# Four graph layers on one core: spare matmuls in the filling and the draining, earlier first weights, second layer's softmax in halves

## The diff under test

TensorE gets a new stage F, `spare`: pairs of matmuls of the identity with itself, 512 columns each, into a PSUM bank that is not in use. F stands 42 times in the order of the filling and 33 times in that of the draining, never in the loop. The attention vectors of the heads are loaded as one row and spread over the partitions by four matmuls into PSUM; the weights of the four heads come by one load each; the dot products of both run first on VectorE. The exponentials, sums and the division of the second layer's softmax go by halves. In the first and the last layer's attention the score columns are copied out of PSUM ahead of the rest. The orders of all engines are others.

```diff
@@ -35,27 +35,27 @@
 
 
 HEAD = {
-    "pe": "AAAAAAAAAAAAXAABABBBBABBBBAAXBABXAAAAAAAASBAACBBBCBABBCCAXBCACBBACBAAAACCAAACCAAC",
-    "dve": "SSAASXASAASAAAXAASAAAAABBSBABBAABBABSAASAABBAAABBABBBAAABAACBBBBBAABABACACBCCXAACBCCBAAABABABCAAABCCCACXBB",
-    "act": "ASAAXASAAXAASAAAAAAAAAASAASBABBBSBXABAABAAABBAAAAAABAAAABAAACABBBBCBAAAXBCBCAAAABBAAACAAABCCCAACCAAAACB",
-    "pool": "SAAAXXAAAAABBBAXBAAAACBAABABBCAAAXACA",
-    "sp": "SSABXXSSXXSXXABXCAX",
+    "pe": "SFFFFFFFFFFAFAFFFFFFFFFFFFFFFFAAFFFAFFAAAAAAAAFABBABBAFFFBBBFAAFBBBAFXAAAAAABAAFBBBBAABCACCCBCCBAAFBXABCBACABACACCXAAAACXFA",
+    "dve": "SSSAAASAASAAASAAAAAAABAABABBBABBSAAAAAAAABASABABABBBBABBCBBBABXASBACBCCAABCCCACBAXABBBABBACXAXBAABAABCCCAC",
+    "act": "ASAAASAAASASAAXAAAAAAAAXAASAXBBBABBABAABAAAAABAABAAAAAAABBABBAXBCBABCSCCAABAAAABCAAABBCCACBACCAAABAAACA",
+    "pool": "SAAAAAXAAABBABXBAAAABAAABCBCBAAAAAXCX",
+    "sp": "SSXSXSXSXXABXBAXCAX",
 }
 
 ORDER = {
-    "pe": "BABBDBCADBCDXCDBCBCACABCDBBDABDAACACACCAADAADCA",
-    "dve": "DCBABADBBDXBADDDBBDCCCCAACCBCAABBBDDABABDADABDACAABADCCCDCDBDA",
-    "act": "XBADBBCABDCBAACCBDABAADCABBADADCDAABCCCDAACAAAAAACBD",
-    "pool": "XACBBABBDCDAAAACA",
-    "sp": "BACXXD",
+    "pe": "BABBDCBADBCDCDBCBCACABDBCBDABDAACCAACCAADAAADCX",
+    "dve": "CDBBAABDBDBDADDBDBCCCCAAXCBACCABBDBDABABDADABDACABAADCDCCDBCDA",
+    "act": "BADCBBABDBCAACCBDABAADACBBADACADDABCCDAACCAAAAAABCXD",
+    "pool": "ABBCABBDXCDAAAAAC",
+    "sp": "BAXCDX",
 }
 
 TAIL = {
-    "pe": "BBBBADBCADBDBDCCACACDBCBBDADBAACACACAADCCAACDBBBDCBDBCDDCBCBCCDBBBCDCCDABCCCDDCDCCDCDDCCCDDCCDCCDCDDDDDDDDDD",
-    "dve": "DBBBBABADCADDDDBBDABCCCCACACACBBDBABDAADDBABADCABAACDCCDBCDDDCDBBBDBDABDDBDBCCCCCCCBDDBBDBCBBDBBCDCBCDCCDDDDDDDDDCDCCCCCCDDDDCDCCDCDCDDDDDDDDDDDDDDDDDD",
-    "act": "BBBADBBACDAACBCACDBADABBCDDAAADACABCADCCAAACAAABCBDDCBBDBCBCCBDDBCBCABDDCDCCDCBBCCDDCCDCDDCDDCCCCDDCCDDDDDDDDDD",
-    "pool": "BABACBBDDCAAAABCCBBCDBCDCDACDCDD",
-    "sp": "ABCBDCCDDD",
+    "pe": "BABBDCBACBCDDDBCBACADCBDABBACAABAADACCAACCDBCDFBBCDBCBDCDCBDCCBFDCDFBBBDFFFCCBCDCDFCFFFFCFFFDCCCDCCDDDCDFCCDFCCFFCDDFFDFDADDFFFFFFDDFDFFFFFDD",
+    "dve": "DCABBABDDBABDDBDBDCAACCCABACCACABBABADADABBDDCADBABCDCDCBDCDCDBBBDBDBDDDCDCBBCCCCCBDDDDBBBDCBBDCBBCBCDDCCDDDCCDDDCDCDCCACDCDDDCDCDCDCDDDDDDDDDDDDDDDDDD",
+    "act": "DBACBBABCDBAACCBADDAABDDAACAABBAABADAACCCDCACABACDBCDBBBBDCCCDBDBDCDBBCADDCCCCBBCCDCDCCDDCCDDDCCDCCDCDDDDDDDDDD",
+    "pool": "ABACBDBBCAAADABBACCBDCBDCCCDDCDD",
+    "sp": "CBDBCCDDAD",
 }
 
...
@@ -80,15 +80,16 @@
         yield from stage
 
 
-def pipeline(eng, key, groups, setup, x, a, b, c, d):
+def pipeline(eng, key, groups, setup, x, a, b, c, d, spare=None):
 
     end = groups - 1
+    fill = [{"F": spare(n, order[key].count("F"))} if spare else {} for n, order in enumerate((HEAD, TAIL))]
     take(HEAD[key], S=setup(), X=series(x(0, True), x(1), x(2), x(3)), A=series(a(0, True), a(1), a(2)),
-         B=series(b(0, True), b(1)), C=c(0, True))
+         B=series(b(0, True), b(1)), C=c(0, True), **fill[0])
     with eng.Fori(4, groups) as g:
         take(ORDER[key], X=x(g), A=a(g - 1), B=b(g - 2), C=c(g - 3), D=d(g - 4))
     take(TAIL[key], A=a(end), B=series(b(end - 1), b(end)), C=series(c(end - 2), c(end - 1), c(end)),
-         D=series(d(end - 3), d(end - 2), d(end - 1), d(end)))
+         D=series(d(end - 3), d(end - 2), d(end - 1), d(end)), **fill[1])
...
@@ -304,7 +306,7 @@
 
         raw_wh = work[:, late:late + 2048].rearrange("p (h c n) -> p h c n", h=H0, c=C)
         raw_wp = work[:, late:late + 2048].rearrange("p (k c n) -> p k c n", k=4, c=C)
-        raw_a = work[:, late + 2048:late + 4096].rearrange("p (h k n) -> p h k n", h=H0, k=2)
+        row_a = work[0:1, late + 2048:late + 4096].rearrange("p (h n) -> p h n", h=H0)
         raw_wf = work[:, late + 2048:late + 3072].rearrange("p (k c n) -> p k c n", k=2, c=C)
         raw_wm = work[:, late + 3072:late + 4096].rearrange("p (k c n) -> p k c n", k=2, c=C)
         assert late + 4096 <= WORK
@@ -314,6 +316,7 @@
         junk = [pt1[:, n // 2, n % 2 * D:n % 2 * D + D] for n in range(2 * T)]
 
         psum = ctx.enter_context(nc.psum_tensor("psum", [P, 8, 512], F32))
+        raw_a = psum[:, 2:2 + H0, :].rearrange("p h (k n) -> p h k n", k=2)
 
         def ring(name, i, uses):
...
@@ -427,9 +432,12 @@
         def _(sp):
             def setup():
 
-                sp.dma_start(raw_wh, io["w_heads"].rearrange("h (c p) n -> p h c n", p=P)).then_inc(raw_heads, 16)
-                yield
-                sp.dma_start(raw_a, io["a_heads"].rearrange("(a h) (k n) -> a h k n", a=1, k=2).broadcast_to([P, H0, 2, D])).then_inc(raw_att, 16)
+                sp.dma_start(row_a, io["a_heads"].rearrange("(a h) n -> a h n", a=1)).then_inc(raw_att, 16)
+                w_h = io["w_heads"].rearrange("h (c p) n -> p h c n", p=P)
+                for h in range(H0):
+                    sp.dma_start(raw_wh[:, h:h + 1], w_h[:, h:h + 1]).then_inc(raw_heads[h], 16)
+                    if h == 1:
+                        yield
                 yield
                 sp.dma_start(raw_wo, io["w_out"].rearrange("(k p) n -> p k n", p=P)).then_inc(raw_out, 16)
                 sp.dma_start(raw_ao, io["a_out"].rearrange("(a k n) -> a k n", a=1, k=2).broadcast_to([P, 2, D])).then_inc(raw_att2, 16)
...
@@ -536,7 +544,7 @@
 
             def rest(g, first=False):
 
-                pool.wait_ge(scores2_ready, g + 1)
+                pool.wait_ge(scores2_ready, T * g + T)
                 po.tensor_tensor(dg2[:, :, :], bc(col(g2[:, 1, :]), [P, T, NODES]),
                                  bc(eye2[:, :].rearrange("p (a n) -> p a n", a=1), [P, T, NODES]), ALU.mult).then_inc(diag2_ready, 1)
...
@@ -562,7 +570,9 @@
                                  ALU.add).then_inc(x1b_ready, 1)
                 yield
                 pool.wait_ge(s_sum_ready, g + 1)
-                po.tensor_tensor(sc, sc, bc(col(sden[:, 0, :]), [P, T * H1, NODES]), ALU.mult).then_inc(s_prob, 1)
+                for b in range(2):
+                    part = sc[:, 8 * b:8 * b + 8, :]
+                    po.tensor_tensor(part, part, bc(col(sden[:, 0, 8 * b:8 * b + 8]), [P, 8, NODES]), ALU.mult).then_inc(s_prob, 1)
                 yield
 
...
@@ -592,7 +603,8 @@
 
             def setup():
 
-                act.wait_ge(raw_heads, 16)
+                for loaded in raw_heads:
+                    act.wait_ge(loaded, 16)
                 sc_.activation(wh[0][:, :, :, :], raw_wh, ACT.Copy).then_inc(heads_rounded, 1)
                 yield
...
@@ -688,13 +700,12 @@
 
                 for t in range(T):
                     RB.arrived(act, g, t)
-                    RB.release(sc_.activation(wh2[:, t, :], RB.bank(t)[:, 0:D + 2], ACT.Copy), t)
-                    yield
-
-                RB.evacuated(act, g, 1)
-                sc_.activation(g2, wh2[:, :, D:D + 2].rearrange("p t k -> p k t"), ACT.Copy, scale=1.0 - SLOPE).then_inc(scores2_ready, 1)
-                yield
-                act.wait_ge(scores2_ready, g + 1)
+                    sc_.activation(g2[:, :, t], RB.bank(t)[:, D:D + 2], ACT.Copy, scale=1.0 - SLOPE).then_inc(scores2_ready, 1)
+                    if t == T - 1:
+                        yield
+                    RB.release(sc_.activation(wh2[:, t, :], RB.bank(t)[:, 0:D], ACT.Copy), t)
+                    yield
+                act.wait_ge(scores2_ready, T * g + T)
                 if not first:
                     act.wait_ge(x1_ready, g)
...
@@ -745,7 +756,7 @@
 
                 for b in range(2):
                     RC.evacuated(act, g, 4 + b)
-                sc_.activation(sc, sc, ACT.Exp, scale=DH ** -0.5).then_inc(s_exp, 1)
+                    sc_.activation(sc[:, 8 * b:8 * b + 8, :], sc[:, 8 * b:8 * b + 8, :], ACT.Exp, scale=DH ** -0.5).then_inc(s_exp, 1)
                 yield
                 yield
...
@@ -774,10 +785,10 @@
                 RD.release(sc_.activation(xt3[:, :, :].rearrange("p c n -> p (c n)"), RD.bank(4), ACT.Copy), 4)
                 yield
                 RD.arrived(act, g, 5)
-                RD.release(sc_.activation(h3[:, :, :], RD.bank(5)[:, 0:T * (D3 + 2)].rearrange("p (t n) -> p t n", t=T), ACT.Copy), 5)
-                yield
-                RD.evacuated(act, g, 5)
-                sc_.activation(g3, h3[:, :, D3:D3 + 2].rearrange("p t k -> p k t"), ACT.Copy, scale=1.0 - SLOPE3).then_inc(scores3_ready, 1)
+                own = RD.bank(5)[:, 0:T * (D3 + 2)].rearrange("p (t n) -> p t n", t=T)
+                sc_.activation(g3, own[:, :, D3:D3 + 2].rearrange("p t k -> p k t"), ACT.Copy, scale=1.0 - SLOPE3).then_inc(scores3_ready, 1)
+                yield
+                RD.release(sc_.activation(h3[:, :, :], own, ACT.Copy), 5)
                 yield
                 act.wait_ge(scores3_ready, g + 1)
...
@@ -796,15 +807,22 @@
             ch_s = Chain(dve, set_chain, 0)
             ch_s.start(0)
 
-            def dot_products(sem, pairs, slots):
```

(68 more changed lines are left out.)

## What the kernel has to compute

```python
def _gat_heads(x, adj, W, a):
    O = W.shape[-1]
    Wh = jnp.einsum('bnf,hfo->bhno', x, W)
    f1 = jnp.einsum('bhno,ho->bhn', Wh, a[:, :O])
    f2 = jnp.einsum('bhno,ho->bhn', Wh, a[:, O:])
    e = f1[:, :, :, None] + f2[:, :, None, :]
    e = jnp.where(e > 0, e, LEAKY_ALPHA * e)
    e = jnp.where(adj[None, None] > 0, e, NEG_INF)
    attn = jax.nn.softmax(e, axis=-1)
    return jnp.einsum('bhnm,bhmo->bhno', attn, Wh)
# first layer
h = jax.nn.elu(_gat_heads(x, adj, W_heads, a_heads))
h = jnp.transpose(h, (0, 2, 1, 3)).reshape(B, N, -1)
out = jax.nn.elu(_gat_heads(h, adj, W_out[None], a_out[None])[:, 0])
y = jnp.maximum(out @ w1 + b1, 0.0) @ w2 + b2 + out     # then normalized, gamma, beta
# second layer
scores = jnp.where(mask, -jnp.inf, jnp.einsum('bhqd,bhkd->bhqk', q, k) * scale)
out = jnp.einsum('bhqk,bhkd->bhqd', jax.nn.softmax(scores, axis=-1), v)
# third layer
out = deg[None, :, None] * (mi + b) + jnp.einsum('ij,bjo->bio', a, mj)
# around them
x = _layernorm(x + _L0_gnn_ref(...)); x = _layernorm(x + _L1_gnn_ref(...))
x = _layernorm(x + _L2_gnn_ref(...)); x = _layernorm(x + _L3_gnn_ref(...))
```

## The kernel as it stood

| | before |
|---|---|
| time, median of 3 (lowest to highest) | 1375.7 us (1373.8 to 1378.69) |
| the profiled execution, its own time | 1374.87 us |
| its span in the profile | 1373.1 us |
| mean granted TensorE clock | 0.973 |
| busy: TensorE, VectorE, ScalarE, GpSimd | 1243.5, 1113.6, 884.6, 559.4 us |
| load of `w_heads` (1024 KB), issue to landing | 5.7 us |
| load of `a_heads`, broadcast (1024 KB), issue to landing | 8.5 us |

### Its profile

The page is one execution under the profiler, slowest core; times in us unless marked ns, Lnnn a source line. Parts: engine busy times, 40 slices in busy tenths (PEclk is TensorE's granted clock), DMA queues, the critical chain, the costliest instruction groups (busy, mean ns, idle before and its releaser), DMA issues.

```text
span 1373.1 us, 39083 instructions
## 1 busy us (share of the span) xinstructions
PE 1243.5 (91%) x13632; PEld 1160.1 (84%) x13632; DVE 1113.6 (81%) x2780; ACT 884.6 (64%) x2695; POOL 559.4 (41%) x507
## 2 busy tenths in 40 slices
PE   1677999999999999999999999999999999999874
PEld 1566999998988999999889999989889999998863
DVE  4556788888888888889888888898888888897653
ACT  2435667666777676766776767667776766667431
POOL 3223444444444434444344444444444344443310
PEclk9979999999999999999999999999999999999965
DMA  6110111111111101010111110111111011100000
GB/s 197 54 32 20 37 36 33 32 40 35 34 42 42 42 27 42 31 42 27 42 42 42 31 38 31 42 31 38 42 42 42 27 36 36 42 27 21 21 13 15
DMA packets 58859, 53.01 MB, mean 39 GB/s; under 512 B 4592, under 2 KB 58416, under 8 KB 58704
## 3 DMA queue, kind: packets, MB, share of 16 engines
q1 hardware_dynamic: 58336, 51.92, 12.8%
q0 software_dynamic: 496, 0.73, 0.3%
HBM read 40.05 MB, written 8.39 MB: 35 GB/s over the span
## 4 chain that ended last, share of the span: by engine, by line
PE 72%; issue 11%; POOL 6%; DVE 5%; ACT 4%; DMA 1%; POOLq 0%; ACTq 0%; SPq 0%; DVEq 0%
PE psum L1128 18%; PE psum L1129 16%; PE psum L1130 16%; POOL hid_lo L553 3%; POOL att_lo L550 3%; PE psum L1285 2%; PE psum L1244 2%; PE psum L1364 2%; PE psum L1348 2%; PE psum L1155 2%; PE psum L1166 2%; PE psum L1335 1%; PE psum L1175 1%; ACT att_hi L708 1%; PE psum L1143 1%
## 5 line engine op out<-in xcount | busy, mean ns | idle before, releaser
L533 POOL TENSOR_TENSOR heads_lo<-work,heads_hi 128x512 fp32r<-128x512 f32 x128 | 168.1, 1324 | 199.4 <-ACT heads_hi L677 199.4
L886 DVE TENSOR_SCALAR work<-work 128x256 f32<-128x256 f32 x256 | 165.7, 697 | 7.8 <-ACT work L685 5.3
L1128 PE MATMUL psum<-share,w_heads_hi 128*128 128x256 f32 x512 | 158.3, 309 | 5.0 <-DVE work L946 2.8
L1128 PE MATMUL psum<-w_out_hi,heads_hi 128*128 128x258 f32 x512 | 150.9, 295 | 0.2 <-POOL heads_lo L533 0.2
L1129 PE MATMUL psum<-w_out_lo,heads_hi 128*128 128x258 f32 x512 | 145.5, 284 | 0.0
L1130 PE MATMUL psum<-share,w_heads_lo 128*128 128x256 f32 x512 | 145.4, 284 | 0.0
L1130 PE MATMUL psum<-w_out_hi,heads_lo 128*128 128x258 f32 x512 | 145.3, 284 | 0.0
L1129 PE MATMUL psum<-share,w_heads_hi 128*128 128x256 f32 x512 | 145.3, 284 | 0.0
L668 ACT ACTIVATE work<-psum 128x512 f32<-128x512 f32 x128 | 76.2, 596 | 77.0 <-PE psum L1130 76.8
L872 DVE BATCH_NORM_STATS2 work<-work 128x6 f32<-128x256 f32 x320 | 119.2, 414 | 4.7 <-POOL work L583 1.5
L683 ACT ACTIVATE work<-work,eps 128x2 f32<-128x2 f32 x160 | 46.4, 290 | 93.5 <-DVE work L877 93.5
(11 more groups left out here) (206 smaller groups left out, 4534.2 us busy)
## 6 DMA issues: line engine op xcount, KB each, us to landing
work<-x_dram SPq DMA_DIRECT2D x64, 256.0 KB, 2.7
work<-xT_dram SPq DMA_DIRECT2D x32, 256.0 KB, 2.6
x_swapped<-x_dram SPq DMA_DIRECT2D x64, 128.0 KB, 2.9
out_dram<-work SPq DMA_DIRECT2D x32, 256.0 KB, 2.2
qkv<-qkv SPq DMA_DIRECT2D x64, 64.0 KB, 2.0
work<-w_heads_dram SPq DMA_DIRECT2D x1, 1024.0 KB, 5.7
work<-a_heads_dram SPq DMA_DIRECT2D x1, 1024.0 KB, 8.5
qkv<-w_out_dram SPq DMA_DIRECT2D x1, 1024.0 KB, 14.9
```

The source lines that it names most:

```text
L533: po.tensor_tensor(ht[1][:, C * h:C * h + C, :], hf[h % 2], ht[0][:, C * h:C * h + C, :].bitcast(F32), ALU.subtract).then_inc(ht_lo, 1)
L886: add[t](ve.tensor_scalar(dst[:, t, :], src[:, t, :], mv[:, t, 0:1], rs[:, t, 0:1], ALU.subtract, ALU.mult))
L1128: te.matmul(out, lhs[0], rhs[0], start=start, stop=False)
```

## Measured

New time over old: 1.0365, so slower.

The changed kernel takes 1427.18 us, median of 4 (1424.68 to 1428.74), against 1375.06 us for the kernel before in the same runs: a ratio of 1.0365, 95% interval 1.0343 to 1.0387. It is 52 us slower. The profiled execution took 1428.74 us, its span is 1426.9 us, and the mean granted TensorE clock went up from 0.973 to 0.989.

The account below looks back on a forecast made before the run. The prediction took TensorE as the loop's limit, busy 38.73 of 40 us, with its one large wait for `hid_lo` unchanged. Gains of 1 + 4 + 3.5 + 7.5 = 16 us gave 1360 us from 1375.7, range 1346 to 1371 us.

Parts of the forecast that it names:

- The loop: In the loop, the path to `hid_lo` stays, and reordering shortens waits TensorE hardly sees: 1 us gain, 4 us either way.
- The start: Before the first matmul, dot products start at 7.5 us, the matmul some 4.6 us earlier; 4 us should last.
- The clock: In filling and draining, spare matmuls hold TensorE at 2.4 GHz: 3.5 us and 7.5 us gained, half the possible maximum.
- The strongest way to the slower side: Spare matmuls delay real work, new orders cost the loop 0.4 us per round: 1382 us; slower by over 0.3%: 0.05.
- The sum: Whole kernel: loop 1, start 4, filling clock 3.5 and end clock 7.5 us make 16 us, from 1375.7 to 1360 us.

## Looking back

### Why the prediction was wrong, and where it was right

The forecast was 1360 us, 16 us faster; measured were 1427.18 us, 52 us slower (ratio 1.0365, 1.0343 to 1.0387).

**The main cause** is a meeting of two instructions in each round of the loop. VectorE writes the last layer's probabilities by two `tensor_scalar` on SBUF; the second now begins 0.2 us after a GpSimd subtraction and is held until that one ends: 1.31 us in place of 0.28 us. The lateness makes the next `tensor_scalar` meet the next GpSimd instruction (1.40 us in place of 0.43 us), and VectorE's work is up to 1.9 us late. TensorE then waits, 0.96 us for `o_lo` (the second layer's output, low part) and 0.41 us for the last layer's probabilities, in waits that weren't there before. A round grew from 38.95 to 41.27 us, 62.7 us over 27 rounds. The meeting is 2.0 us of these 2.3 us a round, some 54 us: in the two kernels that have the whole change without the meeting, a round takes 39.25 us. The other 0.3 us stay open. It was shown from three sides. With one wait more, that starts GpSimd after VectorE, the changed kernel took 1370.45 us. With the `tensor_scalar` written as a `tensor_tensor`, and no wait or order altered, it took 1368.19 us. With one wait in the kernel before, that starts VectorE's operation with GpSimd's, that kernel took 1438.89 us and its round 41.1 us. A fourth came by itself: in the changed kernel with the old orders of the loop, 25 rounds take 39.3 us, and the two in which the `tensor_scalar` is long take 41.3 us. The Trainium skill, "SBUF — State Buffer", section "Who interferes with whom", says that GpSimd shares a pair of SBUF ports with VectorE and that a VectorE operation that can use both of its ports, `tensor_scalar` among them, and a GpSimd instruction shut each other out for a whole instruction; the 1.31 and 1.40 us here, ending 0.09 and 0.28 us behind GpSimd's 1.41 and 1.29 us, agree.

**The loop: "shorten waits of other engines, which TensorE hardly sees", 1 us of gain.** This step failed. It looked at TensorE's one large wait in the loop, for `hid_lo` (the hidden layer's low part), and that part held: the wait is 0.96 us a round as before. But it gave no term to what a new order can do to the durations of the other engines' instructions. They aren't fixed: the kernel before already had three `tensor_scalar` of 1.1 to 1.4 us a round where the same operation takes 0.41 us alone, each ending 0.15 us behind a GpSimd instruction, in a place where TensorE had slack (L886, whose mean on the page is 697 ns). The spread of one form's durations was the sign that went unread. Where in the round such a second lands decides what it costs.

**The start: the first real matmul 4.6 us earlier.** Mis-sized. It starts at 17.12 us in place of 18.24 us, 1.1 us earlier. The dot products begin at 9.84 us, not at the 7.5 us that were estimated, as the eight passes that spread the attention vectors take 7.16 us by themselves; and spare matmuls stand ahead of the real one. The timeline of the changed kernel's start:

```profile
2.64 7.16 PE L1141 MATMUL psum<-work,ones 1*128 1x512 f32 x8 [2.64 <-DMA work<-a_heads_dram]
...
9.73 7.56 PE L1155 MATMUL psum<-ident 128*128 128x512 f32 x20
...
9.84 0.42 DVE L813 CUSTOM_DVE_ANT_0 pt<-work,psum 128x256 f32<-128x256 f32 x1 [8.10 <-PE psum L1141]
...
17.12 0.95 PE L1177 MATMUL psum<-w_att,work 128*128 128x8 f32 x8
```

Without the spare matmuls it starts at 15.73 us, 2.5 us earlier than before, but takes 1.85 us in place of 0.95 us, at a granted clock that reads 1.00 in both. That the 4 us of gain counted for the start came out near is in part luck: without the spare matmuls the filling ends 3.5 us earlier than before (160.54 against 163.99 us), of which this matmul explains 2.5 us.

**The clock: 3.5 us in the filling and 7.5 us in the draining, half of the busy time at the lower level.** Right in mechanism and size. With GpSimd held back so that nothing meets, the kernel took 1380.4 us without the spare matmuls and 1370.45 us with them, 10 us where 11 us were forecast. The draining is 6.8 us shorter with them; the filling 5.0 us in that pair, and 2.6 to 5.6 us over all traces with spare matmuls. The granted clock of the last stretch is 0.97 with them and 0.63 without.

**"The strongest way to the slower side": the new orders cost the loop 0.4 us a round.** The place was right and the size wrong by six times (2.3 us a round), and all that is slower was given a chance of 0.05. A price for each round deserved more, since it counts 28 times, and what an order costs can't be read off the orders alone.

**The sum.** Even without the meeting the change is worth 7 us (1370.45 against 1377.38 us), not the 16 us of the forecast. Its trace, 4.3 us shorter than the trace of before, has the filling 8.5 us shorter and the draining 4.3 us, but the loop 8.5 us longer. The draining gains less than the clock's 6.8 us because without the spare matmuls it is 2.5 us longer than before, a term that the forecast put at nothing in its sum.

What stays open: the loop of both kernels without the meeting is still 0.3 us a round above that of before, 39.25 against 38.95 us. TensorE's idle time is not what grew there (12.01 us in ten rounds against 12.71 us), but the time that the same 4266 matmuls fill (380.18 against 376.83 us). A third meeting, a `tensor_scalar` of the first layer's output head (L962, one of its pair, 1.2 to 1.3 us in the mean in place of 0.28 us) beside the GpSimd addition L569 that the new order put there, remains in them, and TensorE's weight loads wait 0.3 us a round for it; that it is the whole of the 0.3 us wasn't tried. With the old orders in the changed kernel (1375.38 us) that meeting is gone and the round is 39.3 us all the same; which of the halves and the early copies costs that wasn't tried either. That the closer ScalarE copies are what moved GpSimd by 0.18 us is read from the traces; putting TensorE's old order back did restore the old distance of the copies and GpSimd's old start, but the meeting stayed and TensorE got one more wait of 1.0 us a round (1457.95 us, one execution).

### What to carry to other kernels

Before a change of order, look for forms on VectorE whose longest duration is far above their median, and see whether they overlap GpSimd: such a form names a kind of operation that GpSimd can hold. The operation that cost this loop showed no long duration before the change (290 ns at most); it was of that kind, and began within 0.02 us of a GpSimd instruction. So look as well for others of the kind that begin near one: an unrelated shift of 0.2 us can make them meet. Where such an operation lies on the path that sets the end, write the operation in a form that isn't held (here a `tensor_tensor` with a broadcast second input, 59 us of 1427 us), or start the GpSimd instruction after it with a wait. A repeated loop multiplies the smallest of these by its rounds, so a change whose parts act at the ends (10 us for the clock here) and one whose parts act in the loop should be timed apart.

### What the runs showed of the hardware that was not expected

- A `tensor_scalar` of 128 columns, 0.28 us alone, took 1.42 us at most, where it met a GpSimd instruction of 1.29 us. The record of the one that lost need not start later: in the kernel before with the added wait VectorE's began 0.05 us ahead of GpSimd's (624.41 and 624.46 us) and still ended after it. With VectorE's record 0.01 to 0.02 us ahead, VectorE won in all rounds of the kernel before and lost in all rounds of the changed one with TensorE's old order. So the starts in a trace don't tell which of two so close wins.
- A `tensor_tensor` with both inputs in SBUF, at the same place, was never stretched (283 to 292 ns in 64 runs); the GpSimd instruction beside it took 1.63 us in place of 1.28 us. The same page of the Trainium skill, in the same section, has such an operation contend with a GpSimd instruction that reads SBUF, for ports that it calls an exclusive lock. The 0.35 us on GpSimd's side agree that the two contend. A lock for a whole instruction doesn't agree with the measurement, which decides: the second `tensor_tensor` began 0.18 us inside GpSimd's record in each round of the loop and was not held.
- A wait that delays one engine made this kernel faster by 4%: 1427.18 us without it and 1370.45 us with it.
